# Row sums of the last attention from probabilities whose halves GpSimd has added

**Profiler page.** How to read it: one execution, slowest core, us unless ns; L and a number is a source line. 1 busy time by engine, 2 the same in 40 slices (tenths; PEclk the granted TensorE clock), 3 DMA queues, 4 the chain that set the end, 5 groups by cost and what they waited for, 6 DMA issues and landing times.

```text
span 1166.8 us, 24380 instructions
## 1 busy us (share of the span) xinstructions
PE 1019.2 (87%) x9564; PEld 791.3 (68%) x9564; DVE 703.7 (60%) x1956; ACT 670.5 (57%) x1446; POOL 332.3 (28%) x558
## 2 busy tenths in 40 slices
PE   3477878988999999999998869899999988998988
PEld 2234645757767766878886747675986875887877
DVE  4438283784894983876755853684855654556332
ACT  2062636547656648475675468448575565685753
POOL 4012231333521612352431222233233331231221
PEclk7566997999999989999999889899999999999999
DMA  7421414417155542065255513522543435435231
GB/s 255 142 85 47 155 51 122 140 53 212 49 141 161 143 98 64 29 151 141 74 117 145 158 42 80 186 76 65 124 136 80 93 92 131 114 88 127 71 95 60
DMA packets 47315, 128.14 MB, mean 110 GB/s; under 512 B 12640, under 2 KB 17760, under 8 KB 46944
## 3 DMA queue, kind: packets, MB, share of 16 engines
q1 hardware_dynamic: 35680, 88.82, 28.8%
q0 software_dynamic: 11520, 37.76, 10.7%
HBM read 60.47 MB, written 14.68 MB: 64 GB/s over the span
## 4 chain that ended last, share of the span: by engine, by line
PE 46%; DVE 19%; SPq 11%; ACT 10%; DMA 9%; issue 3%; POOL 2%; ACTq 0%; POOLq 0%; DVEq 0%
DVE t_negmax L1559 8%; PE bank L1202 8%; PE bank L1215 7%; SPq L745 5%; ACT t_probs L1384 5%; PE bank L1266 3%; PE bank L1089 3%; DMA t_pair<-in_pieces 3%; SPq L721 3%; PE bank L1052 3%; DMA t_slot1k<-t_stage_hi 3%; DVE t_negmax L1558 3%; PE bank L1115 3%; PE bank L1138 2%; PE bank L1293 2%
## 5 line engine op out<-in xcount | busy, mean ns | idle before, releaser
L1384 ACT ACTIVATE t_probs<-bank 128x512 f32<-128x512 f32 (+1 forms) x512 | 253.9, 590 | 95.5 <-PE bank L1089 48.5
L1559 DVE TENSOR_REDUCE t_negmax<-bank 128x2 f32<-128x512 f32 x384 | 240.1, 683 | 47.3 <-PE bank L1052 37.5
L1202 PE MATMUL bank<-t_page,t_pair 128*128 128x256 f32 x576 | 177.7, 410 | 14.1 <-DMA t_pair<-in_pieces 9.0
L1434 ACT ACTIVATE t_page<-bank,t_resident 128x256 f32<-128x256 f32 x288 | 128.5, 486 | 102.9 <-PE bank L1208 90.8
L1662 DVE TENSOR_TENSOR t_page<-bank,t_page 128x256 f32<-128x256 f32 x248 | 96.8, 419 | 114.4 <-ACT t_page L1434 110.4
L1215 PE MATMUL bank<-t_pair,t_page 128*128 128x128 f32 x1152 | 149.1, 276 | 0.0
L1215 PEld LDWEIGHTS bank<-t_pair,t_page 128*128 128x128 f32 x1152 | 139.3, 191 | 5.0 <-issue 2.5
L927 POOL DMA_DIRECT2D t_pair<-in_pieces x144 | 79.9, 557 | 194.5 <-PE bank L1215 194.5
L1208 PE MATMUL bank<-t_CS,t_pick 128*128 128x256 f32 x248 | 121.4, 489 | 0.0
L1202 PEld LDWEIGHTS bank<-t_page,t_pair 128*128 128x128 f32 x576 | 95.4, 201 | 34.9 <-DMA t_pair<-in_pieces 13.5
L823 POOL TENSOR_TENSOR t_rstd<-t_ve,t_minus_half 128x2 f32<-128x2 f32 x80 | 56.3, 708 | 167.4 <-DVE t_ve L1501 108.4
(11 more groups left out here) (148 smaller groups left out, 1691.9 us busy)
## 6 DMA issues: line engine op xcount, KB each, us to landing
t_pair<-in_pieces POOLq DMA_DIRECT2D x144, 256.0 KB, 3.4
t_slot1q<-t_stage_hi SPq DMA_DIRECT2D x128, 128.0 KB, 2.4
t_slot1k<-t_stage_hi SPq DMA_DIRECT2D x128, 128.0 KB, 2.4
hold<-t_stage_hi SPq DMA_DIRECT2D x32, 256.0 KB
t_slot0q<-hold SPq DMA_DIRECT2D x16, 512.0 KB, 4.6
t_slot0k<-hold SPq DMA_DIRECT2D x16, 512.0 KB, 5.5
t_slot1q<-t_stage_lo SPq DMA_DIRECT2D x64, 128.0 KB, 2.4
t_slot1k<-t_stage_lo SPq DMA_DIRECT2D x64, 128.0 KB, 2.5
```

Of the source, the lines that this page charges most:

```text
L1202: ins = pe.matmul(dst[:, 0:S], expert(b, m, e)[:, 0:C], page(b, "xT", (1, 6)[m])[:, :], start=True, stop=True)
L1384: return act.activation(probs[inst("probs", b, a, h // 4)][:, h % 4, 0:n], bank(b, "sb", a, h)[:, 0:n], ACT.Exp, scale=scale)
L1434: return act.activation(page(b, "G", m, e)[:, :], bank(b, "eu", m, e)[:, 0:S], f, bias=col(bias, e, 1))
L1559: return dve.tensor_reduce(to[:, 0:T, x], src[:, :].rearrange("p (t n) -> p t n", t=T), AX.X, ALU.max, negate=True)
```

**Timings so far.**

| | before |
|---|---|
| time, median of 3 runs | 1165.82 us (1160.87 to 1166.07) |
| profiled execution, its own time | 1168.52 us |
| span in the profile | 1166.8 us |
| TensorE busy with matmuls | 1019.2 us (87%) |
| DVE busy | 703.7 us (60%) |
| ScalarE busy | 670.5 us (57%) |
| GpSimd busy | 332.3 us (28%) |
| mean granted TensorE clock | 0.931 |

**Computes.**

```python
def _mha(x, y, ..., causal):
    xn, yn = _ln(x, ...), _ln(y, ...)
    q = einsum('bsc,hcd->bhsd', xn, wq)
    k = einsum('btc,hcd->bhtd', yn, wk)
    v = einsum('btc,hcd->bhtd', yn, wv)
    a = softmax(einsum('bhsd,bhtd->bhst', q, k) * D ** (-0.5), axis=-1)
    if causal:
        a = a * mask
    o = einsum('bhst,bhtd->bhsd', a, v)
    x_out = x + o @ li1_w + li1_b
    h = gelu(_ln(x_out, ...) @ li2_w + li2_b)
    return x_out + h @ li3_w + li3_b
...
x = x + _mha(x, x, ..., causal=True)     # attention a = 2, n = 0
x = _ln(x, ln2_g, ln2_b)
x = x + _mha(x, ee, ..., causal=False)   # attention a = 3, n = 1, the last one
```

**Modification.** A step `half` on GpSimd follows each `va` of the last attention: in place, it adds the two halves of keys of the tile of probabilities. The sums then take one half of keys in place of two, after `half`, and so after the outputs. Besides, the first transpose of a sample's context waits for the load of the sample directly, where it waited for DVE's statistics. With the new steps and durations the scheduler makes the order of all engines again; its table of priorities is as it was, and has an entry of -8000 for the name `half`.

```diff
--- before.py
+++ after.py
@@ -169,7 +169,7 @@
     add("SP", "load", (), 2 * SP_ISSUE, take=[("X", ()), ("ctx", ())], late=LANDING)
     norm(0, [("load", ())], take=[("front", ())])
     turn(0, 0)
-    add("PE", "tx", (0,), 230, [("lns", (0,))], take=[("bank", ("tx", 0)), ("page", ("cT", 0))])
+    add("PE", "tx", (0,), 230, [("load", ())], take=[("bank", ("tx", 0)), ("page", ("cT", 0))], behind=[("lns", (0,))])
     add("ACT", "cc", (0,), 560, [("tx", (0,))], give=[("bank", ("tx", 0))])
     for c in range(NC):
         add("PE", "p0", (c,), 460, [("tc", (0,)), ("cc", (0,))], take=[("bank", ("p0", c))] + ([("stage", ("0",))] if c == 0 else []),
@@ -280,13 +280,20 @@
                 add("ACT", "ex", (a, h), 477, [("sb", (a, h))], give=[("bank", ("sb", a, h)), ("B", ("sb", a, h))], table="exp")
         for j in range(4):
             hs = range(4 * j, 4 * j + 4)
-            add("PE", "su", (n, j), 890, [("ex", (a, h)) for h in hs], take=[] if j else [("bank", ("sums", n))], give=[("probs", (a, j))], behind=[("su", (n, j - 1))] if j else [])
+            def sums(after, ns):
+                add("PE", "su", (n, j), ns, after, take=[] if j else [("bank", ("sums", n))], give=[("probs", (a, j))], behind=[("su", (n, j - 1))] if j else [])
+
+            if n == 0:
+                sums([("ex", (a, h)) for h in hs], 890)
             if n == 0:
                 add("POOL", "mask", (j,), 1300, [("su", (0, j))])
             add("PE", "va", (a, j), 680 if n == 0 else 890, [("ex", (a, h)) for h in hs] + [("v", (n, t)) for t in range(T)]
                 + ([("mask", (j,))] if n == 0 else []),
                 take=[("bank", ("va", a, j))] + ([("page", ("att", n, k)) for k in range(4)] if j == 0 else []),
                 give=[("probs", (a, j)), ("V1", (n,))], behind=[("va", (a, 0))] if j else [])
+            if n == 1:
+                add("POOL", "half", (j,), 2600, [("va", (a, j))])
+                sums([("half", (j,))], 450)
             add("ACT", "vc", (a, j), 270, [("va", (a, j))], give=[("bank", ("va", a, j))])
         add("ACT", "sc", (n,), 285, [("su", (n, j)) for j in range(4)], take=[("page", ("S", n))], give=[("bank", ("sums", n)), ("sums", (n,))])
         add("PE", "rt", (n,), 230, [("sc", (n,))], take=[("bank", ("rt", n)), ("rr", (n,))], give=[("page", ("S", n))])
@@ -913,6 +920,12 @@
                                              pattern=[[0, 4], [-1, P]], channel_multiplier=1)
                 return ins
 
+            def half(b, j):
+                for s, v in still(pool, "va", b, 3, j):
+                    pool.wait_ge(s, v)
+                e = probs[inst("probs", b, 3, j)]
+                return pool.tensor_tensor(e[:, :, 0:S], e[:, :, 0:S], e[:, :, S:2 * S], ALU.add)
+
             def br(b, n, j):
                 for s, v in still(pool, "rc", b, n):
                     pool.wait_ge(s, v)
@@ -926,7 +939,7 @@
                 vacated(pool, "pair", b, m, g)
                 pool.dma_start(pairs[k][:, :, :], pieces[m][:, 2 * g:2 * g + 2, :]).then_inc(s_paired[k], 16)
 
-            play("POOL", dict(rstd=rstd_, xpre=xpre, yadd=yadd, aff=aff, xop=xop, xsp=xsp, xsa=xsa, xb=xb, causal=causal, mask=mask, br=br, pair=pair))
+            play("POOL", dict(rstd=rstd_, xpre=xpre, yadd=yadd, aff=aff, xop=xop, xsp=xsp, xsa=xsa, xb=xb, causal=causal, mask=mask, br=br, half=half, pair=pair))
 
 
         @block.tensor
@@ -1259,12 +1272,15 @@
             def su(b, n, j):
                 for s, v in still(pe, "ex", *latest("ex", [(b, n + 2, 4 * j + x) for x in range(4)])):
                     pe.wait_ge(s, v)
+                if n == 1:
+                    for s, v in still(pe, "half", b, j):
+                        pe.wait_ge(s, v)
                 dst = begin(b, "sums", n) if j == 0 else bank(b, "sums", n)
                 e = probs[inst("probs", b, n + 2, j)]
-                for t in range(T):
+                for t in range(T - n):
                     for x in range(4):
                         ins = pe.matmul(dst[HR * x:HR * (x + 1), 0:S], sum_lhs[:, j, :], e[:, x, t * S:(t + 1) * S],
-                                        start=j == 0 and t == 0, stop=j == 3 and t == T - 1, tile_position=(0, HR * x),
+                                        start=j == 0 and t == 0, stop=j == 3 and t == T - 1 - n, tile_position=(0, HR * x),
                                         skip_group_check=True)
                 return ins
 
```

**After the run.** The kernel now needs 4.9% more time.

| | after |
|---|---|
| time, median of 4 runs | 1219.6 us (1214.95 to 1223.11) |
| the kernel before beside it, median of 4 | 1163.84 us |
| ratio | 1.0486, 95% interval 1.0441 to 1.0531 |
| profiled execution, its own time | 1220.74 us |
| mean granted TensorE clock | 0.919 |

What follows compares the result with a forecast made beforehand. TensorE was taken to bound the kernel. Removed products worth 9 to 17 us, against about 3 us of added latency, left 6 to 14 us; it took 10, so 1156 us, range 1139 to 1172.

Steps and rivals of the forecast that it cites:

- The new order can move the time by several us either way: All engines: order made anew from changed durations, fixing which DMA landings and transposes TensorE meets; several us either way.
- TensorE bounds the kernel, so the removed products are worth 9 to 17 us: Last attention's sums: half the products go, 17 us less TensorE work, or 9 us by the chain of waits.
- An addition takes 2.6 to 2.9 us, and GpSimd stays under 40%: GpSimd: thirty-two additions of 128x1024 take 83 to 93 us, so its own throughput bounds nothing.
- The additions cost latency alone, about 3 us at the end: Last sample's attention: sums wait for GpSimd, its end moves out about 3 us; elsewhere seven other chains fill the hole.
- The way to the other side: Three probability tiles held longer, steps behind additions: a third leave TensorE idle 2.5 us, 26 against 17 us, 1175 us; slower 0.19.

**Why the prediction was wrong.**

The prediction was 1156 us (range 1139 to 1172), and the kernel took 1219.6 us beside 1163.84 us before. The main cause is the order in which the engines take their steps, which the change makes anew: the changed kernel's order with the work of before put back (no additions, all products) took 1210.97 us against 1159.8, 4.3% of the 4.9%. One small part of the change was enough for such a loss: the edit that lets the first transpose of the context wait for the load, put alone into the kernel before, took 1211.5 us.

- **The new order can move the time by several us either way.** This is the step that failed. The order was treated as noise about zero and put at nothing in the sum; it cost 51 us. The prediction named the changed durations as what makes the order anew and left out the edit of the transpose, which alone costs as much. The two orders aren't independent, as their plans for TensorE are the same in the first 592 of 1936 steps. How much of the 51 us the edit of the sums would cost without that of the transpose was not measured. A third order, with the whole change of the sums, without the transpose's edit and with other priorities, was 1.9% slower. The additions cost 2.4% by themselves in the order of before, so this third order may be as good as that of before; in any case the loss is no fixed price of drawing the order anew.
- **What could have been read before any run** is the length that the scheduler computes for its own plan: 1107 us for the kernel before, 1134 us for the changed one, 1143 us for the transpose's edit alone. It has the sign of both losses and about half or more of their size (27 of 51 us, 36 of 52 us). For the edit of the sums without the transpose's the same code gives a plan of 1154 us, which no run took, so the plans don't put the blame on the transpose alone. The order of before also isn't a draw at random. Its start offsets of the samples are a table of constants some 16.24 us apart, but for one step of 15.24 us, and with even steps of 16.0 or 16.5 us in its place the plan is 1152 or 1146 us long. So the forecast should have leaned to the slower side.
- **TensorE bounds the kernel, so the removed products are worth 9 to 17 us.** The products did go: the sums' busy time fell from 68.38 to 52.66 us. Their worth was below the range. In the order of before, with half the last attention's products left out and nothing added, the kernel took 1158.78 us against 1161.14, ratio 0.9986 (0.9942 to 1.0029), so not more than some 7 us by that interval. In the new order, without whole additions, the halved products were worth 0.3 us, give or take some 8. Why is shown in part. In the new order TensorE's busy time fell by 5.4 us where the sums' own fell by 13, at a granted clock of 0.915 in place of 0.921, and its idle time rose by 6.5 us. In the order of before, the one profiled execution shows the full saving and no more idle time, and five of ten executions were as long as before or longer; what those waited for stays open.
- **An addition takes 2.6 to 2.9 us, and GpSimd stays under 40%.** An addition took 2.36 us and GpSimd came to 33%. Right in kind, the size somewhat high.
- **The additions cost latency alone, about 3 us at the end.** Wrong too, and second in weight. With the additions put into the order of before, where the sums don't wait for them, the kernel took 1187.02 us, 28 us above the same kernel without them. In that kernel DVE is busy 34.4 us longer, as some of its SBUF operations wait until a running addition has ended: an operation that mostly takes 0.17 us took 2.13 us in the changed kernel's timeline. GpSimd also stood idle 48.5 us ahead of its additions, with its later steps behind them. What each of the two has of the 28 us was not tried. The two prices don't add: in the new order the same additions cost 5 to 7 us, which isn't clear of noise, and the 28 us and the 51 us of the order are together more than the 56 us measured.
- **The way to the other side** was named as held tiles and steps standing behind the additions, 1175 us. The hold of tiles was seen, with 7.1 us of ScalarE's waits where the additions ran in the old order. Steps behind the additions may be a part of the 28 us. The greater part of the time came from neither, and it lay 45 us further.

What stays open is why the new orders are worse. In the stages between 200 and 1100 us TensorE falls behind by 119, 83 and 140 matmul records for each 300 us in the first of these orders, with the work of before, partly at a lower granted clock (0.93 and 0.96 where it was 0.96 and 0.99 in the last two), and over the span it is 20.7 us longer busy with the same matmuls and 20.7 us longer idle. Of the idle time 13.4 us are two waits for transfers, of an operand of layer 0's attentions (13.8 to 21.5 us) and of the experts' weights (9.0 to 14.7 us); both grew with the transpose's edit alone too (19.9 and 17.0 us). The count of ScalarE's table loads isn't it: it rose from 60 to 72 with the changed order, but was 57 in the kernel with the transpose's edit alone, which lost as much.

**What to carry to other kernels.**

Where a program makes the order of all engines from assumed durations, a change of one step is two changes. Compare the lengths of the two plans first, which costs no run. Then price the order on its own: run the new order with the old work, or the old order with the new work, before anything is said of the change itself. Split the change into its edits too, as the smallest one can carry the loss. And a microsecond taken from the busiest engine isn't a microsecond of the kernel's time until a run shows it, while work put on GpSimd can be paid by DVE as well.

**What the runs showed of the hardware.**

A GpSimd addition on SBUF holds up some DVE operations until it ends, even one of two elements for each partition. Mean of the 128x2 operation on `t_ve`, first in the changed order without whole additions, then with them:

```profile
L1517 DVE TENSOR_SCALAR t_ve<-t_mv 128x2 f32<-128x2 f32 x72 | 17.8, 248 | 2.5
```

```profile
L1517 DVE TENSOR_SCALAR t_ve<-t_mv 128x2 f32<-128x2 f32 x72 | 27.7, 385 | 2.5
```

It went from 248 to 385 ns. The sharpest rise was in the kernel with the additions in the order of before: 342 to 1222 ns for a product of two SBUF operands (128x128), while reductions from PSUM, DVE's largest group, stayed at 683 and 684 ns between the kernel before and the changed one. Of the two-operand kind the Trainium skill says, in the same section of "SBUF — State Buffer", that a DVE operation with two SBUF inputs takes the shared pair against a GpSimd operation that reads SBUF; the 1222 ns agree.

The other surprise is how little the saved matmuls showed. With half the sums' products left out in the order of before, TensorE was busy 14.7 us less in the profiled execution, and the median time was within the noise. The ten executions of that kernel spread over 17 us, at granted clocks of 0.921 to 0.933, the lower clock with the longer times.
